# Second cross attention's scores as three rounded products, and a scaling of the first self attention moved to GpSimd

### What does this kernel compute?

```python
# second cross attention: 64 batches, 32 query rows, 257 context rows, 16 heads of 64
q = jnp.einsum('bsf,fhd->bshd', inputs_q, wq)
k = jnp.einsum('bsf,fhd->bshd', inputs_kv, wk)
v = jnp.einsum('bsf,fhd->bshd', inputs_kv, wv)
q = q / jnp.sqrt(jnp.asarray(DH, q.dtype))
scores = jnp.einsum('bqhd,bkhd->bhqk', q, k)
attn = jax.nn.softmax(scores, axis=-1)
y = jnp.einsum('bhqk,bkhd->bqhd', attn, v)
out = jnp.einsum('bqhd,hdo->bqo', y, wo) + bo
...
# first self attention: 16 heads of 16, 32 rows a batch
q = rms_norm(proj(Wq), qn_w)
k = rms_norm(proj(Wk), kn_w)
v = proj(Wv)
scores = jnp.einsum('bhnd,bhmd->bhnm', q, k) * scale
attn = jax.nn.softmax(scores, axis=-1)
out = jnp.einsum('bhnm,bhmd->bhnd', attn, v)
```

### What was edited?

In the second cross attention, ScalarE rounds the queries `qk` and the context `rowsT` to float32r (`qk_hi` in two halves, `rT_hi`), VectorE subtracts to get the remainders (`qk_lo`, `rT_lo`), and the scores become high x high + high x low + low x high. The context gets a 258th column of zeros, the buffers of context rows go from four to two, those of transposed context from four to three. In the first self attention GpSimd multiplies the probabilities by the inverse sums, the transpose of the probabilities comes later in VectorE's stream, and the norm's moments are written in place instead of through a copy, one step later. The scratch memory for dynamic DMA is set to 8192 bytes.

```diff
@@ Norm
-        self.nc.vector.bn_aggr(self.m.pair[:], self.m.stats[:]).then_inc(self.s.aggr, 1)
-        dve.wait_ge(self.s.aggr, n + 1)
-        self.nc.vector.tensor_copy(self.m.mv[:, n, :], self.m.pair[:]).then_inc(self.s.kept, 1)
+
+    def moments(self, dve, n):
+
+        dve.wait_ge(self.s.stats, n + 1)
+        self.nc.vector.bn_aggr(self.m.mv[:, n, :], self.m.stats[:]).then_inc(self.s.kept, 1)
@@ cross_plain
-    RB, TB = 4, 4
+    RB, TB = 2, 3
+    PAD = CTX + CTX % 2
...
@@ vector
+                def rows_low(n):
+                    dve.wait_ge(s.rT_hi, n + 1)
+
+                    past(dve, s.s_ps, (n - 1) * HC)
+                    nc.vector.tensor_tensor(m.rT_lo[:, n % 2], m.rowsT[:, n % TB], m.rT_hi[:, n % 2].bitcast(F32), ALU.subtract).then_inc(s.rT_lo, 1)
+
+                def queries_low(n, h):
+                    dve.wait_ge(s.qk_hi, n * 2 + (h + 1))
+
+                    past(dve, s.s_ps, (n - 1) * HC + (h + 1) * HALF)
+                    nc.vector.tensor_tensor(m.qk_lo[:, h], m.qk[:, :, n % GB, h * (H // 2):(h + 1) * (H // 2), :], m.qk_hi[:, h].bitcast(F32), ALU.subtract).then_inc(s.qk_lo, 1)
...
                 def step(g, j, n, u, left):
+                    if n + 2 < B:
+                        rows_low(n + 2)
                     if left > 1:
                         maxima(n + 1, 0)
+                        next_low(n + 2, 0)
...
@@ scalar
+                def rows_high(n):
...
+                    nc.scalar.copy(m.rT_hi[:, n % 2], m.rowsT[:, n % TB]).then_inc(s.rT_hi, 1)
+
+                def queries_high(n, h):
+
+                    past(act, s.s_ps, (n - 1) * HC + (h + 1) * HALF)
+                    nc.scalar.copy(m.qk_hi[:, h], m.qk[:, :, n % GB, h * (H // 2):(h + 1) * (H // 2), :]).then_inc(s.qk_hi, 1)
...
@@ tensor
-                        for f in range(FC):
-                            mm = nc.tensor.matmul(score[h][:, c - h * HALF, 0:CTX], m.qk[:, f, j, c * BT:(c + 1) * BT, :].rearrange("p h q -> p (h q)"),
-                                                  m.rowsT[:, n % TB, f, :], start=(f == 0), stop=(f == FC - 1))
+                        at = slice((c - h * HALF) * BT, (c - h * HALF + 1) * BT)
+                        terms = [(q, r, f) for q, r in ((m.qk_hi, m.rT_hi), (m.qk_hi, m.rT_lo), (m.qk_lo, m.rT_hi)) for f in range(FC)]
+                        for i, (q, r, f) in enumerate(terms):
+                            mm = nc.tensor.matmul(score[h][:, c - h * HALF, 0:PAD], q[:, h, f, at, :].rearrange("p h q -> p (h q)"),
+                                                  r[:, n % 2, f, :], start=(i == 0), stop=(i == len(terms) - 1))
@@ self_attention, vector
+                    if has(-1) and not rotary and n < NT:
+                        after.moments(dve, n - 1)
...
+                    if not rotary and has(1):
+                        probs_T(n + 1)
@@ self_attention, gpsimd
+                def normed(n):
+                    pool.wait_ge(s.rmass, n + 1)
+                    nc.gpsimd.tensor_tensor(m.prob[:], m.prob[:], m.rmass[:].unsqueeze(2).to_broadcast([P, H, S]), ALU.mult).then_inc(s.prob, 1)
@@ kernel
+    nc = bacc.Bacc("TRN2", target_bir_lowering=False, num_devices=1, dynamic_dma_scratch_size=8192)
```

More of the change, by code:

```diff
@@ L137, in __init__, with stats @@
         self.kit, self.nc = kit, kit.nc
-        self.m = kit.buffers(stack, stats=([P, 6], F32), pair=([P, 2], F32), mv=([P, NT, 2], F32), rstd=([P, NT], F32))
-        self.s = kit.sems(f"{stage}_norm", "stats aggr kept eps rstd passed passed_pool")
+        self.m = kit.buffers(stack, stats=([P, 6], F32), mv=([P, NT, 2], F32), rstd=([P, NT], F32))
+        self.s = kit.sems(f"{stage}_norm", "stats kept eps rstd passed passed_pool")
     def tile(self, dve, n, added=None, count=0):
+        self.stats(dve, n, added, count)
+        self.moments(dve, n)
+    def stats(self, dve, n, added=None, count=0):
+        if n > 0:
+            dve.wait_ge(self.s.kept, n)
         if added is not None:
@@ L145, in tile @@
         self.nc.vector.bn_stats(self.m.stats[:], self.kit.X[:, n, :]).then_inc(self.s.stats, 1)
-        hold(dve, self.s.stats, n + 1, self.s.passed)
-        self.nc.vector.bn_aggr(self.m.pair[:], self.m.stats[:]).then_inc(self.s.aggr, 1)
-        dve.wait_ge(self.s.aggr, n + 1)
-        self.nc.vector.tensor_copy(self.m.mv[:, n, :], self.m.pair[:]).then_inc(self.s.kept, 1)
+    def moments(self, dve, n):
+        dve.wait_ge(self.s.stats, n + 1)
+        self.nc.vector.bn_aggr(self.m.mv[:, n, :], self.m.stats[:]).then_inc(self.s.kept, 1)
     def root(self, pool, first, count, calls):
@@ L1407, in cross_plain @@
             st, mix=([P, FC, H, GT], F32), qT=([P, NP_, GT], F32), qk=([P, FC, GB, H, S], F32),
-            rows=([P, RB, KF, D], F32), last=([P, RB, D], F32), rowsT=([P, TB, FC, CTX], F32),
+            rows=([P, RB, KF, D], F32), last=([P, RB, D], F32), rowsT=([P, TB, FC, PAD], F32),
+            qk_hi=([P, 2, FC, H // 2, S], F32R), qk_lo=([P, 2, FC, H // 2, S], F32R), rT_hi=([P, 2, FC, PAD], F32R), rT_lo=([P, 2, FC, PAD], F32R),
             diff=([P, KF, D], F32), r_hi=([P, 2, KF, D], F32R), r_lo=([P, 2, KF, D], F32R),
@@ L1413, in cross_plain @@
         oT = m.qT
-        s = kit.sems(stage, "diff r_hi r_lo s_ps ntop p rmass normed pT_ps p_hi p_lo mix_ps mix0 mix1 "
+        s = kit.sems(stage, "padded qk_hi qk_lo rT_hi rT_lo diff r_hi r_lo s_ps ntop p rmass normed pT_ps p_hi p_lo mix_ps mix0 mix1 "
                      "o_ps o_act o_dve x_ps x_add qk_ps qk_act qk_dve folded summed eps rstd xl biased xlT_ps xlT q_ps q_act q_dve")
@@ L1456, in past, with starts @@
                 engine.wait_ge(sem, value)
+        def starts(n):
+            return any(first(u) == n for u in range(NG + 1))
         def groups(step, last):
@@ L1473, in rows @@
                     past(sp, s.mix1, n - TB + 1)
-                    sp.dma_start(m.rowsT[:, n % TB], d.ctxT[n].rearrange("(f p) k -> p f k", p=P)).then_inc(rowsT_in[n % TB], 16)
+                    sp.dma_start(m.rowsT[:, n % TB, :, 0:CTX], d.ctxT[n].rearrange("(f p) k -> p f k", p=P)).then_inc(rowsT_in[n % TB], 16)
                 rotary.load_narrow(sp)
@@ L1483, in _ @@
                 sp.wait_ge(s.xl, 1)
-                for n in range(2, RB):
+                for n in range(2, 4):
                     rows(n)
@@ L1488, in _ @@
                 turning.load(sp)
-                for n in range(RB, B):
+                for n in range(4, B):
                     rows(n)
@@ L1536, in normed, with next_low @@
                                             ALU.mult).then_inc(s.normed, 1)
+                def rows_low(n):
[6 more added lines that the diff above has]
+                    nc.vector.tensor_tensor(m.qk_lo[:, h], m.qk[:, :, n % GB, h * (H // 2):(h + 1) * (H // 2), :], m.qk_hi[:, h].bitcast(F32), ALU.subtract).then_inc(s.qk_lo, 1)
+                def next_low(n, h):
+                    if n < B and not starts(n):
+                        queries_low(n, h)
                 def probs_low(n):
@@ L1546, in queries @@
                         nc.vector.tensor_copy(m.qk[:, :, batches(u), i, :], kit.psum(i % 6).rearrange("p (f b q) -> p f b q", f=FC, b=GB)[:, :, batches(u)]).then_inc(s.qk_dve, 1)
+                        if i == 11:
+                            queries_low(first(u), 0)
+                    queries_low(first(u), 1)
                 def softmax(n):
@@ L1551, in softmax @@
                     normed(n, 1)
+                    next_low(n + 1, 1)
                 def step(g, j, n, u, left):
+                    if n + 2 < B:
+                        rows_low(n + 2)
                     if left > 1:
                         maxima(n + 1, 0)
+                        next_low(n + 2, 0)
                         if u is not None and left == 2:
@@ L1599, in _ @@
                 queries_T(0, 4)
+                rows_low(0)
                 queries(0)
@@ L1604, in _ @@
                 maxima(0, 1)
+                rows_low(1)
+                queries_low(1, 0)
+                queries_low(1, 1)
                 rotary.rest(dve)
@@ L1677, in _ @@
                     gather(0, c)
+                nc.gpsimd.memset(m.rowsT[:, :, :, CTX:PAD], 0.0).then_inc(s.padded, 1)
                 for c in range(TOPK):
@@ L1700, in queries_T, with next_high @@
                     nc.scalar.mul(m.qT[:, 2 * i - 2:2 * i, span(tiles(u))], kit.psum(6).rearrange("p (a t) -> p a t", a=2)[:, :, span(tiles(u))], DH ** -0.5).then_inc(s.q_act, 1)
+                def rows_high(n):
+                    if n == 0:
+                        act.wait_ge(s.padded, 1)
+                    act.wait_ge(rowsT_in[n % TB], uses(n, TB) * 16)
+                    past(act, s.s_ps, (n - 1) * HC)
+                    nc.scalar.copy(m.rT_hi[:, n % 2], m.rowsT[:, n % TB]).then_inc(s.rT_hi, 1)
+                def queries_high(n, h):
+                    past(act, s.s_ps, (n - 1) * HC + (h + 1) * HALF)
```

(43 more changed lines are left out.)

### What does the profiler show before the change?

How to read it: one execution, slowest core, us unless ns; L and a number is a source line. 1 busy time by engine, 2 the same in 40 slices (tenths; PEclk the granted TensorE clock), 3 DMA queues, 4 the chain that set the end, 5 groups by cost and what they waited for, 6 DMA issues and landing times. The chain is left out here.

```text
span 2446.2 us, 57826 instructions
## 1 busy us (share of the span) xinstructions
PE 2334.9 (95%) x21834; PEld 1829.0 (75%) x21834; DVE 1724.6 (70%) x3937; ACT 1283.9 (52%) x2838; POOL 1216.4 (50%) x1413
## 2 busy tenths in 40 slices
PE   7999999999999999999888997899999999999998
PEld 3557888888888888887555686778888888887565
DVE  6887878787878787876696743756665665653896
ACT  4656757575757575756553142545445445443333
POOL 6874535454545454544231355756446535321466
PEclk9999999999999999999998998999999999999999
DMA  5342211111111111110007188523224324210001
GB/s 196 133 155 57 60 43 43 43 43 43 43 43 43 43 43 42 44 39 15 32 3 241 28 291 281 176 84 105 72 72 104 90 60 103 65 47 28 3 3 37
DMA packets 224758, 189.46 MB, mean 77 GB/s; under 512 B 89313, under 2 KB 212642, under 8 KB 224482
## 3 DMA queue, kind: packets, MB, share of 16 engines
q1 hardware_dynamic: 211186, 154.32, 21.1%
q0 software_dynamic: 9216, 27.28, 4.7%
q10 hardware_dynamic: 4080, 4.16, 0.6%
HBM read 151.37 MB, written 34.31 MB: 76 GB/s over the span
## 5 line engine op out<-in xcount | busy, mean ns | idle before, releaser
L1804 PE MATMUL banks<-rowsT,qk 128*128 128x257 f32 x1024 | 243.2, 380 | 2.0 <-ACT prob L1709 1.4
L299 ACT ACTIVATE ksq<-kT 128x512 f32<-128x512 f32 x256 | 161.0, 629 | 123.5 <-DVE kT L254 121.2
L271 POOL TENSOR_SCALAR rkb<-rkb 128x1024 f32<-128x1024 f32 x64 | 178.0, 2782 | 82.7 <-ACT rkb L311 78.0
L346 PE MATMUL banks<-x_hi,wk_hi 128*128 128x256 f32 x1024 | 214.5, 290 | 1.5 <-DVE kT L254 1.1
L1166 POOL TENSOR_TENSOR prob<-score,rmass 128x96 f32<-128x96 f32 x256 | 87.3, 370 | 253.4 <-DVE rmass L1071 253.4
L1804 PEld LDWEIGHTS banks<-rowsT,qk 128*128 128x128 f32 x1024 | 189.4, 190 | 28.7 <-issue 1.8
L1199 ACT ACTIVATE score<-score,ntop 128x289 f32<-128x289 f32 x256 | 135.4, 530 | 135.3 <-DVE ntop L1067 135.1
L346 PE MATMUL banks<-x_hi,wk_lo 128*128 128x256 f32 x1024 | 206.3, 283 | 0.0
L346 PE MATMUL banks<-x_lo,wk_hi 128*128 128x256 f32 x1024 | 205.9, 282 | 0.4 <-DVE x_lo L246 0.3
L254 DVE COPY kT<-banks 128x512 f32<-128x512 f32 x256 | 175.9, 687 | 42.9 <-PE banks L346 41.0
L1616 POOL DMA_INDIRECT parts<-scratch_expert,address x128 | 132.8, 1037 | 90.2 <-DVE residual L1509 45.6
(11 more groups left out here) (369 smaller groups left out, 6320.7 us busy)
## 6 DMA issues: line engine op xcount, KB each, us to landing
rowsT<-in_ctxT SPq DMA_DIRECT2D x64, 257.0 KB, 3.3
wgu<-in_expert_gu SPq DMA_DIRECT2D x64, 256.0 KB, 3.9
rows<-in_ctx SPq DMA_DIRECT2D x64, 256.0 KB, 3.4
raw<-in_ctx SPq DMA_DIRECT2D x61, 256.0 KB, 2.7
scratch_qT<-qT SPq DMA_DIRECT2D x16, 512.0 KB, 2.6
scratch_kT<-kT SPq DMA_DIRECT2D x16, 512.0 KB, 3.1
q<-scratch_qT SPq DMA_DIRECT2D x64, 128.0 KB
kT<-scratch_kT SPq DMA_DIRECT2D x64, 128.0 KB
```

The costliest lines, as they stand in the source:

```text
L271: nc.gpsimd.tensor_scalar(m.rkb[:, :, 0:ROWS], m.rkb[:, :, 0:ROWS], 1e8, None, ALU.min).then_inc(s.rkb, 1)
L299: nc.scalar.activation(m.ksq[:, 2 * i:2 * i + 2, :], m.kT[:, k, 2 * i:2 * i + 2, 0:ROWS], ACT.Square).then_inc(s.ksq, 1)
L346: mm = nc.tensor.matmul(banks[i][:, a * ROWS:(a + 1) * ROWS], w[:, f, pr * P:(pr + 1) * P], x[:, k, f, :], start=(at == 0), stop=(at == le ...
L1804: mm = nc.tensor.matmul(score[h][:, c - h * HALF, 0:CTX], m.qk[:, f, j, c * BT:(c + 1) * BT, :].rearrange("p h q -> p (h q)"), m.rowsT[:, ...
```

### How fast was the old version?

| What | Value |
|---|---|
| Time, median of 2 runs | 2448.87 us |
| Profiled execution: time, span | 2448.01 us, 2446.2 us |
| Busy over the span: TensorE, VectorE, ScalarE, GpSimd | 2334.9, 1724.6, 1283.9, 1216.4 us |
| Mean granted TensorE clock | 0.982 of full speed |
| 1649 to 1728 us, second cross attention (16 subtractions of probabilities, so eight batches): TensorE, VectorE, ScalarE, GpSimd busy | 78.04, 48.64, 39.84, 43.99 of 79 us |
| 1190 to 1270 us, first self attention, mean of 10 us stretches: TensorE, VectorE, ScalarE, GpSimd busy | 8.98, 9.15, 6.31, 3.40 us |
| Scaling of the probabilities in the first self attention: starts of two in a row | 1215.17 and 1222.01 us |
| Copy of the moments in the first self attention | 14 of 169 ns |
| Score products of the second cross attention | 1024 records, two for each float32 product |

### What was expected?

TensorE was taken to bound the second cross attention and VectorE the first self attention; 25 us and 8 us saved, together 33 us, gave 2416 us, range 2393 to 2445.

### Faster or slower?

Change in run time: +4.7%.

The changed kernel takes 2563.74 us (median of two runs, 2560.47 to 2567.02) against 2448.87 us: a ratio of 1.0469, 95% interval 1.0402 to 1.0536. It is slower by about 115 us.

What follows compares the result with a forecast made beforehand.

Steps and rivals of the forecast that it cites:

- The scores themselves: Second cross attention: new scores take about 2.9 us a batch against 3.48, 0.6 us less, 38 us over 64 batches.
- What the added work costs: Second cross attention: ScalarE roundings 1.6 us, VectorE subtractions 1.9 us a batch; a third of the gain goes, 25 us remain.
- The way to the other side: VectorE's late subtractions hold back mixing products every batch, TensorE's clock falls; half a microsecond a batch, 2480 us; slower 0.04.
- VectorE's room: Ordinary batch of the second cross attention: VectorE rises from about 4.4 to 6.3 us, against 6.5 us for TensorE.
- The first self attention: VectorE loses the scaling, 0.92 us, and a copy of 0.17 us; sixteen steps at 0.5 us give 8 us.

### Why was the prediction wrong?

The main cause of the measured outcome is a wait that the change built in and the prediction did not look for: a loop through a load. The change cut the buffers of transposed context from four to three and at the same time gave them a new, earlier reader, ScalarE's rounding of the context two batches ahead. A buffer is free only when ScalarE has copied the mixed rows of the batch that used it, and with three of them that copy is the instruction just ahead of the rounding in ScalarE's stream. So in nearly every batch ScalarE released the buffer, then stood still for about 2.8 us while the load ran (149.6 us over 52 such waits), and only then rounded the probabilities that TensorE waited for. With a fourth buffer alone put back the kernel took 2465.0 us instead of 2563.7, and one wait was left of the 52. With the old kernel cut to three buffers, without the early reader, it took 2450.6 us, no different from 2447.5 in the same comparison. It takes both: fewer buffers and a reader that comes earlier.

Point by point:

- **The scores themselves.** The prediction said that the three rounded products would take 2.9 us a batch instead of 3.48. That was right: a half of them takes 1.45 us in the trace of the changed kernel, with 0.12 us from product to product. The prediction took a stretch of 79 us for a group of eight batches; in the kernel before a group lasts 87.0 us (1742.06 to 1829.06), of which TensorE is busy 86.04, so that TensorE set the pace there all the same.
- **What the added work costs.** This is the step that failed. The prediction counted the roundings and subtractions as busy time, 1.6 us on ScalarE and 1.9 on VectorE a batch, found room for them beside TensorE, and kept 25 of 38 us. It read the change of the buffer counts as memory made free and did not ask when a load may start, nor which instruction would wait for it. In place of 25 us gained, this part of the change cost about 133 us: the kernel with only the part of the first self attention and the norm took 2430.4 us, with both parts 2563.7.
- **The way to the other side.** The prediction's strongest way to a slower kernel was that VectorE's late subtractions hold back the mixing products and the granted clock falls, with 2480 us. The mixing products were held back and the clock fell, but mostly by ScalarE's wait for the load: TensorE waited 56.5 us in all for the rounded probabilities of ScalarE and 13.7 for VectorE's remainders of them. The clock's share is visible: in one group of eight batches the clock was 0.95 in the changed kernel and 1.00 with the fourth buffer, and TensorE's busy time for the same products 89.55 and 84.14 us, so 5.4 of the 13.4 us between the two groups; its idle time makes the other 8.0. The fall follows the idle stretch: after 2.10 us without work and a few products more, products went from 0.23 us apart to 0.43.
- **VectorE's room.** With the fourth buffer the kernel is still about 35 us behind the one that has only the self attention part. The prediction had put VectorE at 6.3 us a batch, by subtractions of 0.65 us. The same subtractions took 0.81 us (queries) and 0.98 us (context) on average with four buffers, and scalings 0.85. When GpSimd's three passes over the context rows were cut to 16 of 512 columns, they took 0.69, 0.74 and 0.70 us and the kernel 2437.7 us: 27 of the 35 us. So VectorE and GpSimd in each other's way cost about 27 us, which the prediction did not count, though the price stood in its reach: the lengths it took came from subtractions that read one operand from PSUM, and the new ones read both from SBUF. The Trainium skill, "SBUF — State Buffer", section "Who interferes with whom", states that a VectorE instruction with two SBUF inputs contends with a GpSimd instruction that reads SBUF; the traces agree: a subtraction of 64 columns lasted 0.96 us and ended 0.07 us after GpSimd's, where the same one beside an idle GpSimd took 0.22.
- **The order in the streams.** Even with GpSimd's passes cut an ordinary batch took 6.97 us and not 6.5, because VectorE reaches the low parts of the probabilities after the remainders of context and queries, and the last mixing products wait about 0.4 us. Moving the rounding and the remainder of the context to the end of the step, with three buffers, gave 2503.1 us: the stall of ScalarE went (1.2 us of waits for a load instead of 149.6), but TensorE then waited 1.0 to 1.7 us a batch for the remainder.
- **The start of the stage.** The prediction had no term for it. From the first scores to the first full group of eight batches the traces show 104.3 us with only the first self attention's part of the change, 121.2 with the fourth buffer put back, and 119.0 with GpSimd's three passes cut besides: 15 to 17 us more, of which contention with those passes explains about 2. TensorE waits there once 4.7 us for the remainder of the queries and once 5.6 to 6.0 us behind a load of context that the early rounding meets, the same kind of wait as the main cause, and its granted clock is 0.90 to 0.92 instead of 1.00. Behind the start, the groups of eight batches take 85.8 us with GpSimd's passes cut, against 86.6 in the kernel with only the first self attention's part, so that there the new scores do gain a little.
- **The first self attention.** The prediction said 8 us, and the stage itself gave about that: with this part alone, 100.4 us pass from the first inverse sums to TensorE's first instruction of the mixture of experts (1186.80 to 1287.17) instead of 109.3 (1187.63 to 1296.95), 9 us less, and VectorE had set the pace there. But the kernel with this part alone was 17 us faster (2430.4 against 2447.5). The prediction put nothing on the other places of the norm, which lost its copy there too: in the profiled executions the second cross attention is 5 us shorter (686.2 against 691.2, from its first scores to the start of its last output products) and what comes after it 7 us (199.2 against 206.4). That the copy is the reason is not shown.

What stays open: how much of the time at the start of the stage would come back with an earlier load or another order of VectorE's stream was not tried, and the run that cut VectorE's subtractions to slivers (2453.3 us) does not price VectorE's own work, since the slivers still waited for GpSimd.

### What carries over to other kernels?

When a change takes away a buffer, list every reader and ask of each when its load may be issued: count from the last release, add the measured time of a load, and compare with the place of the reader in its engine's stream. An instruction that waits for a load stops everything behind it in the same stream, however little work the engine has: here ScalarE was busy for 54% of the span. A reader that moved two batches ahead could not spare the fourth buffer, which the old reader could. And price an elementwise operation by where its inputs lie and what GpSimd does at the same time, not only by its columns.

### What did the runs show of the hardware?

A VectorE subtraction with both inputs in SBUF waited for the end of a GpSimd operation that reads SBUF, and the other way round, for the length of the instruction and not in proportion to its own: a subtraction of 64 columns, 0.22 us alone, lasted 0.96 us and ended 0.07 us after GpSimd's. The same with 516 columns, in the kernel with four buffers:

```profile
1752.31 1.62 POOL L1690 TENSOR_TENSOR r_lo<-diff,r_hi 128x512 fp32r<-128x512 f32 x1
...
1753.05 1.43 DVE L1556 TENSOR_TENSOR rT_lo<-rowsT,rT_hi 128x516 fp32r<-128x516 f32 x1 [0.28 <-ACT rT_hi L1751]
```

GpSimd ends at 1753.93, and VectorE's subtraction, which takes about 0.7 us alone, at 1754.48, 0.55 us later, having started at 1753.05. Before that, GpSimd's own operation had taken 1.62 us instead of the 1.27 of one that met no such operation; a subtraction of VectorE, from 1751.68 to 1752.78, was still running when it began.
